# Stack loads in the projection stage or in attention: one change to a four-layer vision tower

## The chip, the cores and the metric

The kernel runs on one core of a Trainium2 chip. The metric is the device time of one execution in microseconds (us); the time before is the median of three runs. Instructions and their times come from a hardware profile of one execution.

## The reference

A tower of four layers over 4 images of 513 tokens (a class token and 512 others), width 256, 16 heads of 16. Each layer is an attention block and a feed-forward block with residuals and layer norms. Layers 0, 1 and 3 have softmax attention, layer 2 has attention in segments, and layer 0 has a linear attention block as well. The change touches the softmax ones alone. There the reference computes, for each image and head,

```
q, k, v = x @ Wq.T + bq, x @ Wk.T + bk, x @ Wv.T + bv
S = q @ k.T / sqrt(16)          # layer 1: q, k rotated (rope), S + slope * distance (alibi)
out = softmax(S) @ v
x = x + out @ Wo.T + bo                     # layer 0: out @ Wo.T + bo alone
```

In layer 3 four heads share a key and a value head. In the text, "first layer" is layer 0 (`tok` weights; its class token is no key, so it has 512 keys), "middle layer" is layer 1 (`rope`, with alibi), "last layer" is layer 3 (`gqa`). The last two have 513 keys.

## The kernel before, in words

The program is a row of stages. A stage allocates its own buffers and semaphores, gives each engine its list of instructions, and ends with a barrier of all engines (`Stage.close`, L154). No engine starts the next stage before every engine has come to the end of its list, SyncE (SP), which issues most DMAs, among them.

A softmax layer has two such stages.

**Projection** (`stage_qkv`, L447). For each of 4 images: TensorE multiplies four blocks of 128 query or key rows (L503; in the middle layer also the rotated ones, L511) and five chunks of 114 tokens of values (L495), in the order of `ORDER`, L480. ScalarE and VectorE split each query or key block into three bf16 parts, so that their sum carries the precision of f32: ScalarE copies the block out of PSUM with its bias (L544) and makes part one (L549) and part two (L551), VectorE makes the rest (L590) and part three (L596). VectorE also takes the values out (L573). SP stores parts and values to DRAM (L618, L627) as they come. `parts_out` and `values_out` count these stores' landings.

**Attention** (`stage_attn`, L646). 16 units of 4 heads. Each unit needs a stack of queries and one of keys, 96 rows of 4 x 513 bf16 that hold the three parts in the repeats which make one matmul add up the products of parts, and its values. There are four stack buffers (`QS`, `KS`, index w) and two for values (`VG`, with `VL` and `KL` for the 513th key). A stack load is six DMAs (`load_qk`, L424): the parts repeated 3, 2 and 1 times. Eight more rows (96 to 104) of each stack carry the maxima: in `KS` these are one-hot rows that never change, written once a layer by ScalarE from the small tensor `hot` (L531), in `QS` they are written for each unit.

The work of units overlaps in steps (`steps`, L733, and `plan`, L750). Step -1 runs pass 1 of unit 0 alone: score matmuls (L874) whose row maxima VectorE takes (L1004), then the maxima are transposed into `QS` (L1026, L781, L1097). Step u runs pass 2 of unit u (scores with the maxima subtracted, L931, exponentials on ScalarE, L1092, times values, L844) and pass 1 of unit u + 1 among it. TensorE waits for a stack before pass 1 of its unit (L856) and for values before pass 2 (L921). In the middle layer VectorE adds alibi tables to the scores (L1000); GpSimd (POOL) makes them for each unit (L1105 to L1135) from tables that SP loads at the start of attention (L788 to L792). They lie in `ATW`, where the projection's weights were.

**What stands in common before.** `Stacks` (L384) allocates stacks, values buffers, `hot` and `over_rows` for both stages of a layer, with semaphores that live through the whole kernel, so that counts carry a base per layer. At its start the projection stage loads `hot` and `over_rows` (L608, L609), clears `KL` and `VL` (L556, L557), and ScalarE fills the one-hot rows of all four stacks before its first block:

```
e.wait_ge(hot_in, 32)
r0, r1 = ks.R0, ks.R0 + ks.RA
for w in range(ks.NW):
    e.activation(ks.KS[w][r0:r1, :, :], ks.hot[r0:r1, :, :].to_broadcast([ks.RA, GH, T]), ACT.Copy)
```

At its end SP issues, behind the last stores, the stacks and values of the first units, as soon as the stores of the first images have landed (L629 to L638):

```
ks.load_qk(e, 0, 0, 0)
e.wait_ge(values_zero, ks.number + 1)
e.wait_ge(values_out, ks.values_base + 16 * NV)
ks.load_v(e, 0, 0)
ks.load_qk(e, 0, 1, 1)
ks.load_v(e, 0, 1)
ks.load_qk(e, 1, 0, 2)
ks.load_qk(e, 1, 1, 3)
```

With `keep` (first and last layer) the stage does not wait for the remaining stores; attention's SP does so instead (L793 to L795). In the middle layer it waits at the end of the projection stage (L639 to L642). In attention, SP then loads the other units in a loop, each when its buffer is free (L797 to L810).

Of the kernel before, what the change touches and what calls it, by code (L numbers as in the profile page):

```python
# [26 lines left out]
P = 128  # L27
B = 4
# [10 lines left out]
NH = 16  # L39
# [39 lines left out]
def build(nc, a, out):  # L79
    ctx = ExitStack()  # L80
    with ctx:
# [35 lines left out]
        parts_out = [sem(f"parts_out{r}") for r in range(2)]  # L117
        values_out = sem("values_out")
        stack_loaded = [sem(f"stack_loaded{w}") for w in range(4)]
        values_loaded = [sem(f"values_loaded{r}") for r in range(2)]  # L120
        values_zero = sem("values_zero")
# [262 lines left out]
        class Stacks:  # L384

            NW = 4
            R0 = NSLOT * HD
            RA = 2 * GH
            NV = len(QCH)
            PART_DMA = 16 * NPART  # L390
            LD = 96

            def __init__(self, number, k0, keep):
                self.number, self.k0, self.keep = number, k0, keep
                self.KCH = [(c, min(P, T - c)) for c in range(k0, T, P)]
                self.over = self.KCH[-1][1] == 1
                self.VLD = 16 + 16 * GH * self.over
                self.mem = ExitStack()
                NC = len(self.KCH)
                self.QS = [self.sb(f"QS{w}", [P, GH, T], BF16) for w in range(self.NW)]  # L400
                self.KS = [self.sb(f"KS{w}", [P, GH, T], BF16) for w in range(self.NW)]
                self.VG = [self.sb(f"VG{r}", [P, NC - self.over, GH * VW]) for r in range(2)]
                self.KL = [self.sb(f"KL{r}", [P, GH, VW], BF16) for r in range(2)]
                self.VL = [self.sb(f"VL{r}", [P, GH * VW]) for r in range(2)]
                self.over_rows = self.sb("over_rows", [P, GH + 1])
                self.hot = self.sb("hot", [P, GH, 1])
                self.parts_base = 1 + number * B * self.PART_DMA
                self.values_base = 1 + number * B * 16 * self.NV
                self.loaded_base = number * (B * NG // self.NW) * self.LD
                self.v_loaded_base = Stacks.v_loaded_total  # L410
                Stacks.v_loaded_total += B * NG // 2 * self.VLD
                if keep:
                    self.own_parts(self.sb)

            v_loaded_total = 0

            def sb(self, name, shape, dt=F32):
                return self.mem.enter_context(nc.sbuf_tensor(f"layer{self.number}_{name}", shape, dt))

            def own_parts(self, sb):  # L420
                self.parts = [[sb(f"part{n}_{r}", [P, KB, T], BF16) for n in range(3)] for r in range(2)]
                self.vs = [sb(f"vs{c}", [TP, NH * VW]) for c in range(len(QCH))]

            def load_qk(self, e, i, r, w):  # L424
                for dst, src, many in ((self.QS, QSD, ((0, 1, 3), (1, 1, 2), (2, 1, 1))),
                                       (self.KS, KSD, ((0, 3, 1), (0, 2, 1), (0, 1, 1)))):
                    rows = src.rearrange("m b s (d g j) t -> (m b) s d g j t", d=HD, j=GH)[i, :, :, r]
                    p0 = 0
                    for s0, n, times in many:
                        p1 = p0 + n * times * HD  # L430
                        part = rows[s0:s0 + n] if times == 1 else rows[s0:s0 + 1].to_broadcast([times, HD, GH, T])
                        e.dma_start(dst[w][p0:p1, :, :], part.rearrange("s d j t -> s d (j t)")).then_inc(stack_loaded[w], 16)
                        p0 = p1

            def load_v(self, e, i, r):
                v = VD.rearrange("m b t c -> (m b) t c")
                c0, cn = self.KCH[0]
                full = len(self.KCH) - self.over
                e.dma_start(self.VG[r][0:cn, 0:full, :],
                            v[i, c0:c0 + full * cn, r * P:r * P + P].rearrange("(c t) f -> t c f", t=cn))\  # L440
                    .then_inc(values_loaded[r], 16)
                for j in range(GH * self.over):
                    e.dma_start(self.VL[r][VW * j + VW - 1:VW * j + VW, VW * j:VW * j + VW],
                                v[i, T - 1:T, r * P + VW * j:r * P + VW * j + VW]).then_inc(values_loaded[r], 16)


        def stage_qkv(layer, rope, ks):  # L447
# [195 lines left out]
            st.close()  # L643


        def stage_attn(k0, alibi, ks):  # L646

# [2299 lines left out]
```

## Time and profile before

| | us |
|---|---|
| median of 3 runs | 3442.72 (3434.38 to 3458.68) |
| the profiled execution | 3457.1 |
| its span, first to last instruction | 3455.3 |
| TensorE (PE) busy | 2492.4 (72%) |
| VectorE (DVE) busy | 1824.6 (53%) |
| ScalarE (ACT) busy | 1043.5 (30%) |
| GpSimd (POOL) busy | 544.1 (16%) |
| mean granted TensorE clock | 0.833 of full speed |

The profiled execution is one of many and lies near the slow end of the runs shown. Times in a timeline count from the start of the span. `PEld` is the loading of weights into TensorE. A name such as `DVEq` or `ACTq` as a releaser is the engine's sequencer: a count that it raised, not the end of an instruction. SP's issues stand with the time that SP took to issue, not with the transfer. `DMA share` is the mean busy share of 16 DMA engines. `PEclk` is the granted clock.

### The profile page before, as it was taken

Reading aid. Unit: us, or ns where it says so; the run is one execution under the profiler, and the core shown is the slowest. Engines: PE = TensorE matmul, PEld = TensorE weight load, DVE = VectorE, ACT = ScalarE, POOL = GpSimd, SP = SyncE. Lnnn points to the kernel's source line nnn. Section 1 sums busy time; section 2 is a strip of 40 time slices with the busy share of each in tenths; the row PEclk is TensorE's granted clock in tenths of the full one; section 3 lists DMA queues with packets and bytes.
Section 4 is the critical chain, followed back from the end, with each engine's and each line's share of the span. In section 5 each row is a group of like instructions: output and inputs, shape, how many; then the busy total and the mean of one; then the engine's idle time right before and its main releaser. Section 6 shows DMA issues by size and latency. Waiting matters only on the chain. (4 is left out here: it accounts for less than half of the span.)

```text
span 3455.3 us, 48318 instructions
## 1 busy us (share of the span) xinstructions
PE 2492.4 (72%) x13164; PEld 1406.5 (41%) x13165; DVE 1824.6 (53%) x4471; ACT 1043.5 (30%) x1906; POOL 544.1 (16%) x495
## 2 busy tenths in 40 slices
PE   5588868767528387878799995744597368888697
PEld 3233335544315123333466673423365233333354
DVE  2477745532235378877455553896122436666442
ACT  3255542211012034444322211112132224544343
POOL 0000000140130234444100000332401300000111
PEclk9799988788759668787899997876699586998898
DMA  6322103022233311110000002000211251221000
GB/s 199 95 57 51 40 22 123 26 71 75 63 120 88 91 25 38 37 37 19 25 1 1 0 1 98 0 0 20 77 61 47 75 146 29 50 46 31 4 0 25
DMA packets 137642, 174.09 MB, mean 50 GB/s; under 512 B 20102, under 2 KB 120118, under 8 KB 136470
## 3 DMA queue, kind: packets, MB, share of 16 engines
q1 hardware_dynamic: 111702, 143.94, 14.8%
q0 software_dynamic: 13824, 16.93, 1.8%
q10 hardware_dynamic: 11968, 11.54, 1.0%
q8 instruction: 58, 0.95, 0.1%
q14 instruction: 90, 0.74, 0.1%
HBM read 108.21 MB, written 64.05 MB: 50 GB/s over the span
## 5 line engine op out<-in xcount | busy, mean ns | idle before, releaser
L1092 ACT ACTIVATE stage_E<-stage_S 128x513 f32<-128x513 f32 x800 | 470.6, 600 | 573.8 <-PE stage_S L931 294.2
L874 PE MATMUL stage_slot<-layer_KS,layer_QS 96*128 96x512 bf16 x768 | 351.7, 459 | 201.0 <-DVEq L950 80.2
L1004 DVE TENSOR_REDUCE stage_mx<-stage_slot 128x1 f32<-128x512 f32 x512 | 327.9, 686 | 66.2 <-PE stage_slot L874 61.2
L931 PE MATMUL stage_S<-layer_QS,layer_KS 104*128 104x257 bf16 (+1 forms) x1536 | 324.0, 303 | 18.5 <-ACT stage_E L1092 14.1
L844 PE MATMUL stage_AV<-stage_E,layer_VG 128*32 128x257 f32 (+1 forms) x3072 | 281.9, 456 | 14.8 <-ACT stage_E L1092 13.9
L2261 PE MATMUL stage_gu<-stage_xT,FW 128*128 128x342 f32 x816 | 255.4, 457 | 0.0
L874 PEld LDWEIGHTS stage_slot<-layer_KS,layer_QS 96*128 96x128 bf16 x768 | 79.7, 104 | 425.9 <-DVE stage_mx L1004 140.7
L1000 DVE CUSTOM_DVE_ANT_0 stage_scr<-stage_slot,stage_G 128x512 f32<-128x512 f32 x256 | 172.3, 687 | 58.9 <-PE stage_slot L874 34.9
L931 PEld LDWEIGHTS stage_S<-layer_QS,layer_KS 104*128 104x128 bf16 x1536 | 133.6, 104 | 153.8 <-issue 61.0
L2261 PEld LDWEIGHTS stage_gu<-stage_xT,FW 128*128 128x128 f32 x816 | 156.0, 193 | 68.6 <-issue 3.5
L301 PE MATMUL stage_tr<-ident,stage_ln_xn 114*128 114x114 f32 x144 | 33.1, 406 | 208.0 <-DVE stage_ln_xn L226 207.9
L1135 POOL TENSOR_SCALAR stage_G<-ATW,stage_SL 128x969 f32<-128x969 f32 x64 | 173.6, 2713 | 13.4 <-POOL stage_G L1135 7.3
L1064 DVE SCALAR_TENSOR_TENSOR stage_S<-ATW,stage_SL,stage_S 128x513 f32<-128x513 f32 (+3 forms) x256 | 140.0, 553 | 43.8 <-PE stage_S L931 38.7
L2278 PE MATMUL stage_py<-FW,stage_h 128*114 128x256 f32 x612 | 150.1, 381 | 11.1 <-DVE stage_ya L2429 11.1
L2088 PE MATMUL stage_bk<-FW,stage_hT 128*128 x416 | 112.6, 409 | 56.0 <-issue 38.9
L2441 DVE TENSOR_TENSOR stage_h<-stage_sg,stage_gu 128x342 f32<-128x342 f32 x102 | 52.0, 510 | 175.7 <-ACT stage_sg L2330 175.6
L2131 POOL DMA_INDIRECT stage_XN<-y_slots,stage_pos x72 | 82.9, 1151 | 390.9 <-DMA y_slots<-stage_ys 369.6
L2061 PE MATMUL stage_bk<-FW,stage_xT 128*128 x352 | 137.9, 543 | 5.1 <-issue 4.1
L362 POOL TENSOR_TENSOR H<-H,stage_tmp 114x256 f32 x72 | 52.4, 727 | 549.0 <-DVE stage_tmp L351 544.8
L2330 ACT ACTIVATE stage_sg<-stage_gu 128x342 f32<-128x342 f32 x102 | 46.6, 457 | 298.9 <-PE stage_gu L2261 298.7
L503 PE MATMUL stage_pq<-XT,ATW 128*128 x384 | 99.4, 409 | 46.8 <-ACTq L534 35.6
L495 PE MATMUL stage_pv<-ATW,stage_xb 128*114 128x512 f32 (+1 forms) x240 | 113.5, 600 | 22.1 <-DVE stage_vs L573 13.5
(300 smaller groups left out, 4009.1 us busy)
## 6 DMA issues: line engine op xcount, KB each, us to landing
layer_VG<-v_rows SPq DMA_DIRECT2D x48, 256.0 KB
stage_xs<-x_slots SPq DMA_DIRECT2D x44, 256.0 KB, 2.8
y_slots<-stage_ys ACTq DMA_DIRECT2D x44, 256.0 KB, 2.2
x_slots<-stage_zero SPq DMA_DIRECT2D x1, 10240.0 KB, 33.2
layer_QS<-q_parts SPq DMA_DIRECT2D x48, 192.4 KB
layer_KS<-k_parts SPq DMA_DIRECT2D x48, 192.4 KB
v_rows<-layer_vs SPq DMA_DIRECT2D x32, 228.0 KB
FW<-in_L_w SPq DMA_DIRECT2D x3, 2304.0 KB, 20.6
```

Source lines behind the costliest of these rows:

```text
L495: m = e.matmul(pv[n % 2][0:qn, :], xb[:, kb, q0:q0 + qn], ATW[:, kb, 512:1024], start=kb == 0, stop=kb == KB - 1)
L844: m = e.matmul(AV[VW * j:VW * j + VW, W0 + h0:W0 + h0 + hw], VG[r][0:cn, c, VW * j:VW * j + VW], E[(r * NC + c) % 2 * GH + j][0:cn, h0:h0 ...
L874: e.matmul(ps[0:qn, :], QS[w1][0:R0, j, q0:q0 + qn], KS[w1][0:R0, j, K0:K0 + 512], start=True, stop=True).then_inc(slot_ready, 1)
L931: m = e.matmul(tile[0:cn, W0 + h0:W0 + h0 + hw], KS[w][0:R1, j, c0:c0 + cn], QS[w][0:R1, j, h0:h0 + hw], start=True, stop=True)
L1000: e.tensor_tensor_reduce(scr[n % 2][0:qn, :], ps[0:qn, :], G1[0:qn, j, C0 - q0:C0 - q0 + 512], 1.0, -BIG, ALU.add, ALU.max, mx[0:qn, i, j, ...
L1004: e.tensor_reduce(mx[0:qn, i, j, 0:1], ps[0:qn, :], AX.X, ALU.max).then_inc(slot_used, 1)
L1064: e.scalar_tensor_tensor(out=v, in0=D2[0:cn, C0:C0 + T - c0], scalar=SL[r][0:cn, j:j + 1], in1=v, op0=ALU.mult, op1=ALU.add).then_inc(sa_r ...
L1092: e.activation(E[(r * NC + c) % 2 * GH + j][0:cn, :], S2[(r * N2 + s) % 2][0:cn, W0:W0 + T], ACT.Exp, scale=HD ** -0.5).then_inc(e_ready, 1)
L1135: e.tensor_scalar(G1[:, j, :], D1[:, :], SL[r1][:, j:j + 1], None, ALU.mult)\
L2061: m = e.matmul(o, xT[r][:, kb, g, :], FW1[:, kb, bass.ds(col, GW)], start=kb == 0, stop=kb == KB - 1)
L2261: m = e.matmul(gu[slot][g][:, 0:CW], FW1[:, kb, w0:w0 + P], xT[r][:, kb, :], start=kb == 0, stop=kb == KB - 1)
L2278: m = e.matmul(y, hb[(r * NX + x) % 2][b][:, TP * j:TP * j + TP], FW2[:, x * NHB + b, :], start=b == 0, stop=b == NHB - 1)
```

## The change

`Stacks` and the semaphores that outlive stages are gone. Each stage has its own buffers. The projection stage ends with its stores and a wait for all of them, in all three layers; it has no one-hot rows to fill, nothing to clear and no loads at its end. Attention loads `hot` and `over_rows` itself, then the stacks of units 0 to 3 and the values of units 0 and 1; its VectorE clears `KL` and `VL`, its ScalarE fills the one-hot rows. TensorE and VectorE wait for that fill (`kh_ready`) before its first use only. The alibi tables of the middle layer are loaded right behind the first stack. The loop for later units is as before. The core of the diff:

```diff
-        class Stacks:
...
-        def stage_qkv(layer, rope, ks):
+        def stage_qkv(layer, rope):
...
-            if not ks.keep:
-                ks.own_parts(st.sb)
-            parts, vs = ks.parts, ks.vs
+            parts = [[st.sb(f"part{n}_{r}", [P, KB, T], BF16) for n in range(3)] for r in range(2)]
             xb = st.sb("xb", [P, KB, T])
+            vs = [st.sb(f"vs{c}", [TP, NH * VW]) for c in range(len(QCH))]
...
                 @block.scalar
                 def _(e):
-                    e.wait_ge(hot_in, 32)
-                    r0, r1 = ks.R0, ks.R0 + ks.RA
-                    for w in range(ks.NW):
-                        e.activation(ks.KS[w][r0:r1, :, :], ks.hot[r0:r1, :, :].to_broadcast([ks.RA, GH, T]), ACT.Copy)
                     e.wait_ge(attn_loaded[layer], 48)
...
                 @block.vector
                 def _(e):
-                    for r in range(2):
-                        e.memset(ks.KL[r][:, :, :], 0.0)
-                        m = e.memset(ks.VL[r][:, :], 0.0)
-                    m.then_inc(values_zero, 1)
...
-                    hot, over_rows = ks.hot, ks.over_rows
-                    e.dma_start(hot[ks.R0:ks.R0 + ks.RA, :, :], a["hot"][P - ks.R0 - ks.RA:P - ks.R0]).then_inc(hot_in, 16)
-                    e.dma_start(over_rows[:, :], a["over_rows"]).then_inc(hot_in, 16)
...
                     for r in range(2):
-                        e.wait_ge(parts_out[r], ks.parts_base + 2 * SLOT_DMA)
-                    ks.load_qk(e, 0, 0, 0)
-                    e.wait_ge(values_zero, ks.number + 1)
-                    e.wait_ge(values_out, ks.values_base + 16 * NV)
-                    ks.load_v(e, 0, 0)
-                    ks.load_qk(e, 0, 1, 1)
-                    ks.load_v(e, 0, 1)
-                    ks.load_qk(e, 1, 0, 2)
-                    ks.load_qk(e, 1, 1, 3)
-                    if not ks.keep:
-                        for r in range(2):
-                            e.wait_ge(parts_out[r], ks.parts_base + B * SLOT_DMA)
-                        e.wait_ge(values_out, ks.values_base + B * 16 * NV)
+                        e.wait_ge(half[r], B * SLOT_DMA + 1)
+                    e.wait_ge(v_out, B * 16 * NV + 1)
             st.close()
...
-        def stage_attn(k0, alibi, ks):
+        def stage_attn(k0, alibi):
...
                 @block.sync
                 def _(e):
+                    e.dma_start(hot[R0:R1, :, :], a["hot"][P - R0 - RA:P - R0]).then_inc(hot_ready, 16)
+                    e.dma_start(over_rows[:, :], a["over_rows"]).then_inc(hot_ready, 16)
...
+                    load_qk(0, 0, 0, 0)
                     if alibi:
                         e.dma_start(D1[:, :], a["alibi_q"]).then_inc(tables_in, 16)
...
-                    for r in range(2):
-                        e.wait_ge(parts_out[r], ks.parts_base + B * ks.PART_DMA)
-                    e.wait_ge(values_out, ks.values_base + B * 16 * ks.NV)
...
+                    load_qk(1, 0, 1, 1)
+                    if over:
+                        e.wait_ge(own, 2)
+                    load_v(0, 0, 0)
+                    load_v(1, 0, 1)
+                    load_qk(2, 1, 0, 2)
+                    load_qk(3, 1, 1, 3)
                     with e.Fori(0, NU // NW - 1) as i:
...
                 @block.tensor
                 def _(e):
                     e.sem_inc(e_used, 2)
+                    e.wait_ge(own, 2)
...
                                 if s == 0:
                                     e.wait_ge(slot_used, 2 + n0)
-                                    e.wait_ge(values_loaded[r], ks.v_loaded_base + VLD * (pair + 1))
+                                    if isinstance(u, int) and u == 0:
+                                        e.wait_ge(kh_ready, NW)
+                                    e.wait_ge(v_loaded[r], VLD * (pair + 1))
...
                 @block.vector
-                    e.memset(ML[:, :, :], 0.0).then_inc(own, 2)
+                    e.memset(ML[:, :, :], 0.0)
...
+                    for r in range(2):
+                        e.memset(KL[r][:, :, :], 0.0)
+                        e.memset(VL[r][:, :], 0.0).then_inc(own, 1)
+                    e.wait_ge(hot_ready, 32)
...
                                 if over:
-                                    e.wait_ge(stack_loaded[w1], ks.loaded_base + LD * (quad + (1 if w == NW - 1 else 0) + 1))
+                                    e.wait_ge(loaded[w1], LD * (quad + (1 if w == NW - 1 else 0) + 1))
+                                    if isinstance(u, int) and u == -1:
+                                        e.wait_ge(kh_ready, NW)
...
                 @block.scalar
                 def _(e):
                     e.sem_inc(e_ready, 2)
                     e.sem_inc(ou_ready, 2)
+                    e.wait_ge(hot_ready, 32)
+                    for w in range(NW):
+                        e.activation(KS[w][R0:R1, :, :], hot[R0:R1, :, :].to_broadcast([RA, GH, T]), ACT.Copy).then_inc(kh_ready, 1)
```

The six DMAs of a stack load, their order and their sources are the same in both kernels.

## Rows read from the trace of the kernel before

**Rows 1.** TensorE timeline, starts of attention: start us, us, engine, line, what [idle before <-releaser]
```profile
132.45 1.01 PE L874 MATMUL stage_slot<-layer_KS,layer_QS 96*128 96x512 bf16 x2 [25.98 <-DVEq L950]
...
148.68 0.61 PE L931 MATMUL stage_S<-layer_QS,layer_KS 104*128 104x257 bf16 x2 [1.11 <-ACT layer_QS L1097]
...
1194.15 1.22 PE L874 MATMUL stage_slot<-layer_KS,layer_QS 96*128 96x512 bf16 x2 [20.83 <-DVE stage_mx L1000]
...
2845.33 1.01 PE L874 MATMUL stage_slot<-layer_KS,layer_QS 96*128 96x512 bf16 x2 [27.51 <-DVEq L950]
```

**Rows 2.** SyncE queue timeline at the seams of the first, middle and last layer
```profile
105.80 2.25 SPq L627 DMA_DIRECT2D v_rows<-layer_vs  x3
...
108.31 2.63 SPq L432 DMA_DIRECT2D layer_QS<-q_parts  x3
...
129.47 1.64 SPq L432 DMA_DIRECT2D layer_KS<-k_parts  x3
...
1144.94 1.82 SPq L627 DMA_DIRECT2D v_rows<-stage_vs  x3
...
2817.14 2.29 SPq L627 DMA_DIRECT2D v_rows<-layer_vs  x3
```

**Rows 3.** GpSimd timeline, middle layer, first slope instruction
```profile
1188.77 0.38 POOL L1105 TENSOR_SCALAR stage_slopes<-stage_slopes 128x64 f32<-128x64 f32 x1 [69.18 <-DMA stage_DL<-in_alibi_over]
```

**Rows 4.** ScalarE timeline, projection stages of the middle and last layer
```profile
1039.05 0.63 ACT L549 ACTIVATE stage_part<-stage_xf 128x513 bf16<-128x513 f32 x1
...
2743.42 7.31 ACT L531 ACTIVATE layer_KS<-layer_hot 8x2052 bf16<-8x2052 f32 x4 [2.94 <-DMA layer_over_rows<-in_over_rows]
```

**Rows 5.** TensorE timeline, first batches of projection, and a later batch
```profile
31.69 5.78 PE L503 MATMUL stage_pq<-XT,ATW 128*128 x16 [31.69 <-ACTq L534]
...
50.96 1.93 PE L495 MATMUL stage_pv<-ATW,stage_xb 128*57 128x512 f32 x4 [0.66 <-DVE layer_vs L573]
...
2743.60 6.61 PE L503 MATMUL stage_pq<-XT,ATW 128*128 x16 [3.89 <-ACTq L534]
...
2762.87 1.93 PE L495 MATMUL stage_pv<-ATW,stage_xb 128*57 128x512 f32 x4 [0.66 <-DVE layer_vs L573]
...
2809.83 1.89 PE L503 MATMUL stage_pq<-XT,ATW 128*128 x8
...
2811.56 3.60 PE L495 MATMUL stage_pv<-ATW,stage_xb 128*114 128x512 f32 x8
```

**Rows 6.** VectorE timeline, starts of the projection stages
```profile
26.70 0.11 DVE L556 MEMSET layer_KL<- 128x64 uint32 x1 [24.52 <-PEq L155]
...
1034.17 0.70 DVE L587 TENSOR_TENSOR stage_xf<-stage_xf,stage_rot 128x513 f32<-128x513 f32 x1
...
2741.44 0.11 DVE L556 MEMSET layer_KL<- 128x64 uint32 x1 [3.19 <-PEq L155]
```

**Rows 7.** VectorE timeline, last layer, a wait for landed values
```profile
2792.07 0.69 DVE L573 TENSOR_TENSOR layer_vs<-stage_pv,ROWS 114x512 f32<-114x512 f32 x1 [0.37 <-DMA v_rows<-layer_vs]
```

**Rows 8.** SyncE queue timeline, value stores of the middle and last layer
```profile
1117.46 1.81 SPq L627 DMA_DIRECT2D v_rows<-stage_vs  x3
...
2781.91 2.40 SPq L627 DMA_DIRECT2D v_rows<-layer_vs  x3
```

**Rows 9.** stretches: us, busy PE PEld DVE ACT POOL, PEclk, DMA share, GB/s
```profile
144.00:145.00 1.00, 0.57 (x8) 0.14 (x4) 0.82 (x3) 0.00 (x0) 0.00 (x0) 0.50 0.00 0
...
180.00:181.00 1.00, 1.00 (x11) 0.32 (x11) 0.96 (x2) 0.39 (x1) 0.00 (x0) 1.00 0.13 53
...
181.50:182.00 0.50, 0.50 (x9) 0.15 (x8) 0.50 (x2) 0.48 (x1) 0.00 (x0) 1.00 0.04 16
...
1125.00:1126.00 1.00, 1.00 (x6) 0.90 (x5) 0.69 (x1) 0.19 (x1) 0.00 (x0) 1.00 0.08 28
...
1173.00:1177.00 4.00, 0.32 (x1) 0.00 (x0) 0.00 (x0) 0.00 (x0) 0.00 (x0) 0.50 0.93 259
```

**Rows 10.** SyncE queue timeline, first layer, query stack load inside attention
```profile
171.25 2.25 SPq L432 DMA_DIRECT2D layer_QS<-q_parts  x3
```

More of the change, by code:

```diff
@@ L381, in _ @@
                         prefetch(e)
-        class Stacks:
[L386 to L444, printed above, removed]
@@ L471, in stage_qkv @@
             p3_ready = st.sem("p3_ready")
-            hot_in = st.sem("hot_in")
+            half = [st.sem(f"stack_out{r}") for r in range(2)]
             xb_ready = st.sem("xb_ready")
@@ L655, in stage_attn @@
             nk = T - k0
-            KCH, over = ks.KCH, ks.over
+            KCH = [(c, min(P, T - c)) for c in range(k0, T, P)]
             NC = len(KCH)
+            over = KCH[-1][1] == 1
             N2 = (NC - over) * GH + over
@@ L675, in stage_attn @@
             OWN = 3
-            R0, RA, NW = ks.R0, ks.RA, ks.NW
+            R0 = NSLOT * HD
+            RA = 2 * GH
             R1 = R0 + RA
+            NW = 4
             MT = ((0, 2), (2, NQ))
-            QS, KS, VG, KL, VL = ks.QS, ks.KS, ks.VG, ks.KL, ks.VL
-            over_rows = ks.over_rows
+            QS = [st.sb(f"QS{w}", [P, GH, T], BF16) for w in range(NW)]
+            KS = [st.sb(f"KS{w}", [P, GH, T], BF16) for w in range(NW)]
+            VG = [st.sb(f"VG{r}", [P, NC - over, GH * VW]) for r in range(2)]
+            KL = [st.sb(f"KL{r}", [P, GH, VW], BF16) for r in range(2)]
+            VL = [st.sb(f"VL{r}", [P, GH * VW]) for r in range(2)]
             E = [st.sb(f"E{n}", [P, T]) for n in range(2 * GH)]
@@ L691, in stage_attn @@
             ML = st.sb("ML", [P, 2, GH])
+            over_rows = st.sb("over_rows", [P, GH + 1])
+            hot = st.sb("hot", [P, GH, 1])
             slot = [st.psum(f"slot{r}", [P, 512]) for r in range(2)]
@@ L708, in stage_attn @@
             C0 = QCH[-1][0]
+            loaded = [st.sem(f"loaded{w}") for w in range(NW)]
+            v_loaded = [st.sem(f"v_loaded{r}") for r in range(2)]
             slot_ready = st.sem("slot_ready")
@@ L717, in stage_attn @@
             m_ready = st.sem("m_ready")
+            hot_ready = st.sem("hot_ready")
+            kh_ready = st.sem("kh_ready")
             own = st.sem("own")
@@ L810, in _ @@
                     load_v(NU - 1, NU // 2 - 1, 1)
-                LD = ks.LD
-                VLD = ks.VLD
+                LD = 96
+                VLD = 16 + 16 * GH * over
                 @block.tensor
@@ L2731, in _ @@
                 prefetch_ffn(0, "L0")(e)
-                for s in (*parts_out, values_out):
-                    e.sem_inc(s, 1)
                 e.wait_ge(const_loaded, 48)
@@ L2752, in build @@
         none = lambda e: None
-        ks = Stacks(0, 1, True)
-        stage_qkv(0, False, ks)
-        stage_attn(1, False, ks)
-        ks.mem.close()
+        stage_qkv(0, False)
+        stage_attn(1, False)
         stage_project(1024, 512, True, none)
@@ L2767, in build @@
         stage_norm()
-        ks = Stacks(1, 0, False)
-        stage_qkv(2, True, ks)
-        stage_attn(0, True, ks)
-        ks.mem.close()
+        stage_qkv(2, True)
+        stage_attn(0, True)
         stage_project(1024, 512, False, none)
@@ L2784, in build @@
         stage_norm()
-        ks = Stacks(2, 0, True)
-        stage_qkv(4, False, ks)
-        stage_attn(0, False, ks)
-        ks.mem.close()
+        stage_qkv(4, False)
+        stage_attn(0, False)
         stage_project(1024, 512, False, none)
```

56 lines of the change are left out of this document (37 added, 19 removed).

## The prediction

> **What bounds the kernel now.** I read the page's table of slices first, to find the three softmax layers, and then the timelines of the engines at the seams between their projection stage and their attention stage, since the change touches nothing else. On TensorE's timeline the first score matmul of the first layer stands behind 25.98 us of idleness, that of the last layer behind 27.51 us, and in the middle layer the second pair of score matmuls, the first that needs a table, behind a further 20.83 us [rows 1]. Nothing computes there. The queue timeline of SyncE (SP) says why: its last store of values ends at 105.80 + 2.25 = 108.05, at 108.31 it begins the stack loads, and the last of them is issued at 129.47 + 1.64 = 131.11; the first matmul follows 1.3 us later [rows 1, 2]. The barrier between the stages waits for SP to get through its list, so 23 us of issuing stand on the path, though attention's first pass needs one stack of the four. In the middle layer GpSimd (POOL) starts its slope tables only at 1188.77, when the last alibi table has landed behind those stacks [rows 3].
>
> A second cost lies at the start of each projection stage: ScalarE fills the one-hot rows of the four key stacks, 7.31 us, before its first share of the projection [rows 4]. TensorE's first matmul waits for ScalarE too in the first and last layer (its releaser is ACTq) [rows 5].
>
> **The start of the projection stage.** The change takes the one-hot fill and its two loads from here.
>
> - First layer: VectorE begins at 26.70 [rows 6]; TensorE would start some 0.4 us later, at 27.1, instead of 31.69. From there I rebuild the first batch: 16 matmuls in 5.78 us as before, then four groups at 1.73 us each (2811.56 - 2809.83), then two value chunks in 3.60 us and a wait of 0.7 for VectorE, 4.3, to the start of the fifth value chunk: the pace of an undisturbed batch [rows 5]. That chunk starts at 27.1 + 5.8 + 6.9 + 4.3 = 44.1, not 50.96: 6.9 us.
> - Last layer: 2741.4 + 0.4 + 6.6 + 6.9 + 4.3 = 2759.7, not 2762.87 [rows 5, 6]: 3.2 us.
> - Middle layer: VectorE bounds this stage and its rotation is ready at 1034.17 + 0.70 = 1034.87, while ScalarE takes it up at 1039.05 [rows 4, 6]: with 0.1 us of handover 4.1 us.
>
> Sum 14.2 us. Bounds: the lower is zero, if the first batch has slack that I don't see; the upper is 22, the whole fill in each of three layers. Near the sum I allow 4 us either way.
>
> **The seam.** Removed ahead of the barrier: the 24 DMAs of four stacks and two of values (ten in the layers with a 513th key). Added: the stage now waits until its own stores have landed, and attention issues the two one-hot loads and then the stacks, first stack first. For each layer I count from the end of the last value store.
>
> - Landing of the stores. VectorE once waited for a batch's values until 2792.07, and their issue had ended at 2781.91 + 2.40 = 2784.31: 7.8 us [rows 7, 8]. In the middle layer traffic faded (share 0.08) within 1125 to 1126, against an issue that ended at 1119.27: at most 6.7 us [rows 8, 9]. I take 7.8 and 6.5.
> - The barrier: 1.3 us, as before [rows 1, 2].
> - Two small issues: 0.6 us each, by three stores in 1.82 us [rows 2]: 1.2.
> - The first stack's load. Inside attention one load of 2 x 96 rows of 4104 bytes (788 KB) begins to issue at 171.25 [rows 10], and the traffic after it runs thin (share 0.13) to 181 and dies at about 181.5 (share 0.04) [rows 9]: 10.3 us. This is the term I trust least.
>
> So the first matmul stands at 7.8 + 1.3 + 1.2 + 10.3 = 20.6 us after the last store. Before it was 132.45 - 108.05 = 24.4 in the first layer and 2845.33 - 2819.43 = 25.9 in the last [rows 1, 2]: gains of 3.8 and 5.3 us.
>
> Middle layer: the five alibi loads follow the first stack instead of all four. They are 128 x (969 + 969 + 513 + 64 + 16) x 4 bytes = 1.30 MB; from 1173 to 1177 the queues moved 259 GB/s [rows 9], so 5.0 us. POOL starts 6.5 + 1.3 + 1.2 + 10.3 + 5.0 = 24.3 us after the last store, not 1188.77 - 1146.76 = 42.0 [rows 2, 3]: 17.7 us. Sum 26.8 us.
>
> What moves and costs nothing: the fill of 7.31 us now runs on ScalarE at the start of attention. It is done about 10 us after the barrier and is first read by the score matmuls of step 0 and by the maxima copy just before, some 16 us after the first matmul (148.68 - 132.45) [rows 1]; the first pass covers it, and without that cover it would cost 7 us in each layer. The four memsets of the last-key buffers, the first of them 0.11 us [rows 6], run while the loads are in flight. The second stack and the values must be there at that same step 0: the second lands 10.3 us behind the first and the values (256 KB each) about 1 us apiece after it, a slack of some 4 us. Stacks three and four come 21 and 31 us after the first; they are needed a step apart, later than that. SP's in-order list makes the next values' load wait behind all this issuing, but in the first layer that pair came only 39 us after the first matmul [rows 10].
>
> Two rules of the Trainium skill speak here. "DMA: Bandwidth & Descriptors", section "Rules for kernel authors", advises to issue a DMA early, compute, and wait late. By that the change is wrong: it exposes 11.5 us in each layer. The rows differ: nothing computed while these loads were issued [rows 1, 2]. The same page, "Anatomy of one DMA", fits a DMA, on the path that GpSimd issues, as 2.0 us and bytes at 436 GB/s; that would be 3.8 us for the stack, not 10.3, and the gain 60 us, not 41.
>
> **Sum.** 14.2 + 26.8 = 41.0 us. The profiled execution took 3457.1 us (span 3455.3), which is 14.4 above the median of the runs shown; it would go to about 3416. The same saving off the median 3442.72 is 3402.
>
> **Rivals.**
> - Forecast, both gains: 0.70. For it speaks that both waits are idle engines with a named releaser.
> - B, seam only: the first batch of the projection is held by something else, and the 14 us are lost later in that stage. 3443 - 27 = 3416. Against it: later batches run without such a gap. 0.11.
> - C, the slower side: the queue doesn't finish the stacks in order. Attention's first matmul then waits until all four have drained, as they did from 108.31 to 144.0 (share 0.00 from there) [rows 2, 9]: 35.7 us instead of 10.3. Per layer 25.4 more in two layers, and in the middle one 42.0 (all stacks and tables, 1188.77 - 1146.76) instead of 15.3, so 26.7: 77 us. 3443 - 41 + 77 = 3479. It decides where the first stack needs more than 24 us (41 / 3 + 10.3). Against it: the load of rows 10 ended as a whole within 10.3 us, and stores and values of each stage come through in turn. 0.06.
> - D, the first stack at the full rate of rows 9: 788 KB at 259 GB/s is 3.0 us, 22 us more gain, 3380. Against it is the thin tail at share 0.13, which is 2 of 16 engines. The Trainium skill's fit above would land close by; its section "Why a DMA increments its semaphore by 16 and not by 1" has a copy run on as many engines as divide its outer dimension, which for the copies here with an outer 3 or 2 means 3 or 2, and the trace agrees by that share. 0.04.
> - E, step 0 starves: second stack or values come late, some 5 us per layer beyond the slack. 3443 - 41 + 15 = 3417. 0.06.
> - F, the early loads were cover after all: what held the barrier was not SP, so it comes no sooner, and the exposed 1.2 + 10.3 us per layer stay: 3443 - 14 + 35 = 3464. Against it: the fixed 1.3 us between SP's last issue and the first matmul. This is how the Trainium skill's "Rules for kernel authors" ("DMA: Bandwidth & Descriptors") would come true. 0.03.
>
> **Range and chances.** The terms bound the forecast at gains of 28 to 54 us (start 10 to 18; seam 27, plus or minus 3 per layer for the landing and the load). Runs of the kernel before lie between 3434.38 and 3458.68, so 10 us either way for the median: 3379 to 3425. This takes in B, D and E. One per cent is 34 us, about what a measurement can tell from no change. The forecast passes that in some four of five cases, 0.56; D adds 0.04, B and E 0.04: faster 0.64. C gives 0.05 slower. The rest, 0.31, is within one per cent.
>
> **What would show it.** In the changed kernel the first matmul of each projection stage should come within 1 us of the barrier; from the last value store to the first score matmul I expect 19 to 22 us in the first and last layer; POOL's first slope table some 24 us after the middle layer's last store; and no idle TensorE over 2 us at step 0. A first score matmul 40 us after the store would be C; a pause at step 0, E; a projection stage of unchanged length, B.

## The result, and the profile after

| | before | after |
|---|---|---|
| median, us (runs) | 3445.2 (4) | 3407.75 (4) |
| ratio to before, 95% interval | | 0.9879 (0.9836 to 0.9921) |
| a second timing of the changed kernel, 6 runs | 3448.03 | 3404.53, ratio 0.9874 (0.9845 to 0.9902) |
| profiled execution (span), us | 3457.1 (3455.3) | 3403.11 (3401.3) |
| mean granted clock in it | 0.833 | 0.845 |

The change saves 37 to 44 us, 1.2 to 1.3%; 41 were forecast. TensorE's timeline after (start, us, engine, line, what, idle before and its releaser), to be held against [rows 1, 5]:

```profile
26.96 6.75 PE L435 MATMUL stage_pq<-XT,ATW 128*128 x16 [26.96 <-ACTq L462]
...
44.77 1.93 PE L427 MATMUL stage_pv<-ATW,stage_xb 128*57 128x512 f32 x4 [0.73 <-DVE stage_vs L497]
...
123.83 1.01 PE L827 MATMUL stage_slot<-stage_KS,stage_QS 96*128 96x512 bf16 x2 [24.25 <-DMA stage_KS<-k_parts]
...
140.06 1.04 PE L886 MATMUL stage_S<-stage_QS,stage_KS 104*128 104x257 bf16 x4 [1.11 <-ACT stage_QS L1061]
...
1153.91 1.01 PE L827 MATMUL stage_slot<-stage_KS,stage_QS 96*128 96x512 bf16 x2 [23.79 <-DMA stage_KS<-k_parts]
...
1163.14 1.22 PE L827 MATMUL stage_slot<-stage_KS,stage_QS 96*128 96x512 bf16 x2 [8.22 <-DVE stage_mx L958]
...
2806.57 1.01 PE L827 MATMUL stage_slot<-stage_KS,stage_QS 96*128 96x512 bf16 x2 [22.95 <-DMA stage_KS<-k_parts]
```

The idle time ahead of the first score matmul is nearly as long as before (24.25 for 25.98), but its releaser is another: a DMA, the key stack. The work itself stands earlier. Step 0 (L886) follows 16.2 us later with 1.11 us idle, as before. SyncE's queue after, for [rows 2], and GpSimd's first slope instruction, for [rows 3]:

```profile
98.92 2.49 SPq L551 DMA_DIRECT2D v_rows<-stage_vs  x3
109.56 0.30 SPq L712 DMA_DIRECT2D stage_hot<-in_hot  x1
...
110.32 2.39 SPq L727 DMA_DIRECT2D stage_QS<-q_parts  x3
...
119.71 7.72 SPq L727 DMA_DIRECT2D stage_QS<-q_parts  x3
...
1128.85 2.40 SPq L551 DMA_DIRECT2D v_rows<-stage_vs  x3
1137.86 0.30 SPq L712 DMA_DIRECT2D stage_hot<-in_hot  x1
...
1138.93 1.99 SPq L727 DMA_DIRECT2D stage_QS<-q_parts  x3
...
2782.93 2.14 SPq L551 DMA_DIRECT2D v_rows<-stage_vs  x3
2792.45 0.30 SPq L712 DMA_DIRECT2D stage_hot<-in_hot  x1
...
2793.22 2.00 SPq L727 DMA_DIRECT2D stage_QS<-q_parts  x3
```
```profile
1157.76 0.38 POOL L1069 TENSOR_SCALAR stage_slopes<-stage_slopes 128x64 f32<-128x64 f32 x1 [54.29 <-DMA stage_DL<-in_alibi_over]
```

From the end of the last value store (101.41, 1131.25, 2785.07) this gives, forecast in brackets:

| us | first | middle | last |
|---|---|---|---|
| landing and barrier, to the first small issue | 8.2 (9.1) | 6.6 (7.8) | 7.4 (9.1) |
| small issues | 0.8 (1.2) | 1.1 (1.2) | 0.8 (1.2) |
| first stack, issue to first score matmul | 13.5 (10.3) | 15.0 (10.3) | 13.3 (10.3) |
| first score matmul | 22.4 (20.6) | 22.7 | 21.5 (20.6) |
| GpSimd's tables | | 26.5 (24.3) | |

A second profile of the changed kernel gives 12.8, 14.1 and 13.1 us for the first stack, 21.5, 21.9 and 21.8 to the first score matmul, and 25.9 to GpSimd's tables, so these figures move by up to 1 us from one execution to another.

The profiled executions lie 54 us apart, more than the medians. Only 35 of it stands in the stages that the change touches: step 0 comes 8.6 us sooner in the first layer (from the start of the span), and 17.4 and 8.9 us sooner in the middle and the last, counted from the start of the projection stage. Some 15 us more lie in the last layer's attention behind step 0, where the instructions are the same in both kernels. Stretches of it, before and then after (us, busy PE PEld DVE ACT POOL, PEclk, DMA share, GB/s):

```profile
2845.00:3232.00 387.00, 327.72 (x2608) 137.95 (x2610) 250.07 (x559) 184.26 (x304) 0.00 (x0) 0.85 0.16 36
```
```profile
2806.60:3178.00 371.40, 308.03 (x2603) 131.25 (x2607) 249.01 (x554) 183.97 (x304) 0.00 (x0) 0.92 0.18 42
```

VectorE and ScalarE are busy for the same time, TensorE for 20 us less at a granted clock of 0.92 for 0.85. That is how these two executions differ, and it can't be put down to the change: over twelve profiles of these kernels the mean granted clock of the first 371 us of this stretch lay anywhere from 0.85 to 0.94, at 0.89 in the second profile of the changed kernel and at 0.93 in that of the kernel before with the fill alone moved.

### The profile page after: what moved, and what is told of

Same layout as the page of the kernel before. It is cut to its first block and busy times, and to the rows that moved or that the text cites. A ratio compares the mean times of both kernels' runs of the same rounds, so it can differ in the third digit from the quotient of the medians.

```text
span 3401.3 us, 48325 instructions
## 1 busy us (share of the span) xinstructions
PE 2460.4 (72%) x13164; PEld 1397.7 (41%) x13165; DVE 1823.5 (54%) x4471; ACT 1046.4 (31%) x1909; POOL 543.9 (16%) x495
## 5 line engine op out<-in xcount | busy, mean ns | idle before, releaser
L827 PE MATMUL stage_slot<-stage_KS,stage_QS 96*128 96x512 bf16 x768 | 341.1, 445 | 183.6 <-DMA stage_KS<-k_parts 71.0
L886 PE MATMUL stage_S<-stage_QS,stage_KS 104*128 104x257 bf16 (+1 forms) x1536 | 315.8, 297 | 18.0 <-ACT stage_E L1056 13.6
L797 PE MATMUL stage_AV<-stage_E,stage_VG 128*32 128x257 f32 (+1 forms) x3072 | 272.9, 443 | 15.0 <-ACT stage_E L1056 14.0
L827 PEld LDWEIGHTS stage_slot<-stage_KS,stage_QS 96*128 96x128 bf16 x768 | 78.5, 103 | 406.1 <-DVE stage_mx L962 139.1
L886 PEld LDWEIGHTS stage_S<-stage_QS,stage_KS 104*128 104x128 bf16 x1536 | 132.1, 103 | 147.8 <-issue 59.4
L1099 POOL TENSOR_SCALAR stage_G<-ATW,stage_SL 128x969 f32<-128x969 f32 x64 | 173.5, 2711 | 13.3 <-POOL stage_G L1099 8.1
L2242 PEld LDWEIGHTS stage_py<-FW,stage_h 128*114 128x114 f32 x612 | 107.5, 178 | 51.9 <-DVE stage_ya L2393 12.6
```

What stands on the lines that cost most here:

```text
L797: m = e.matmul(AV[VW * j:VW * j + VW, W0 + h0:W0 + h0 + hw], VG[r][0:cn, c, VW * j:VW * j + VW], E[(r * NC + c) % 2 * GH + j][0:cn, h0:h0 ...
L827: e.matmul(ps[0:qn, :], QS[w1][0:R0, j, q0:q0 + qn], KS[w1][0:R0, j, K0:K0 + 512], start=True, stop=True).then_inc(slot_ready, 1)
L886: m = e.matmul(tile[0:cn, W0 + h0:W0 + h0 + hw], KS[w][0:R1, j, c0:c0 + cn], QS[w][0:R1, j, h0:h0 + hw], start=True, stop=True)
L1099: e.tensor_scalar(G1[:, j, :], D1[:, :], SL[r1][:, j:j + 1], None, ALU.mult)\
L2242: m = e.matmul(y, hb[(r * NX + x) % 2][b][:, TP * j:TP * j + TP], FW2[:, x * NHB + b, :], start=b == 0, stop=b == NHB - 1)
```

## The experiments

Times are medians; "before" beside each group was 3443.49 (21 runs), 3448.03 (17) and 3450.6 (11). The ratio is that to before.

**The fill alone moved** (kernel before).

```diff
 def _(e):   # ScalarE, projection
-    e.wait_ge(hot_in, 32)
-    r0, r1 = ks.R0, ks.R0 + ks.RA
-    for w in range(ks.NW):
-        e.activation(ks.KS[w][r0:r1, :, :], ks.hot[r0:r1, :, :].to_broadcast([ks.RA, GH, T]), ACT.Copy)
     e.wait_ge(attn_loaded[layer], 48)
...
             e.activation(parts[qk][1][:, m, :], rest[r][:, :], ACT.Copy).then_inc(p2_ready, 1)
+    e.wait_ge(hot_in, 32)
+    r0, r1 = ks.R0, ks.R0 + ks.RA
+    for w in range(ks.NW):
+        e.activation(ks.KS[w][r0:r1, :, :], ks.hot[r0:r1, :, :].to_broadcast([ks.RA, GH, T]), ACT.Copy)
```

> The kernel before with one edit: ScalarE's one-hot fill moves from the start of the projection stage to the end of ScalarE's list in that stage; the loads of all stacks stay ahead of the barrier. Theory (two separate gains): the start gain alone. In the first layer the first projection matmul comes near 27.0 us instead of 31.7 and the fifth value chunk near 45 instead of 51; the first score matmul still comes 24.4 us after the last value store in the first layer and 25.9 in the last. Time 8 to 14 us under the kernel before. Rival (seam only): the start gives nothing, same time as before. Rival (a changed clock makes the gain): no shift at the seams that stays, time anywhere within 15 us of before.

Measured: 3428.55, ratio 0.9952 (0.9929 to 0.9975), some 16 us by the ratio and 15 between the medians, above the 8 to 14 expected, though the interval reaches down to 9. TensorE's timeline of this kernel:

```profile
27.73 6.01 PE L503 MATMUL stage_pq<-XT,ATW 128*128 x16 [27.73 <-ACTq L530]
...
44.80 1.93 PE L495 MATMUL stage_pv<-ATW,stage_xb 128*57 128x512 f32 x4 [0.73 <-DVE layer_vs L573]
...
125.64 1.01 PE L874 MATMUL stage_slot<-layer_KS,layer_QS 96*128 96x512 bf16 x2 [26.02 <-DVEq L950]
```

The start is that of the changed kernel; the seam is that of before (125.64 less the store's end at 101.07: 24.6; 25.0 and 25.1 in the other two layers, GpSimd's tables 41.9). The last store ends 7.0, 2.1 and 3.8 us sooner than before, 12.8 in all, counted as in the part on the start below. The start gain exists by itself; B falls.

**The fill put back** (changed kernel, on scratch buffers).

```diff
 def _(e):   # ScalarE, projection
+    e.wait_ge(hot_in, 32)
+    for w in range(4):
+        e.activation(khd[w][96:104, :, :], hotd[96:104, :, :].to_broadcast([8, GH, T]), ACT.Copy)
     e.wait_ge(attn_loaded[layer], 48)
```

> The changed kernel with one addition: a fill of the same size (4 times 8 x 2052), onto scratch buffers that nobody reads, and its two loads stand again at the start of ScalarE's list in the projection stage. Theory (two separate gains): the seam's gain alone. First projection matmul at 31.7 us again, from the last value store to the first score matmul 22.4 us as in the changed kernel; time 8 to 14 us over the changed kernel, some 22 to 27 under the kernel before. Rival (start only): as slow as the kernel before. Rival (seam only, the start worth nothing): as fast as the changed kernel.

Measured: 3425.12, ratio 0.9952 (0.9930 to 0.9975), some 16 us under before, less than the 22 to 27 expected. First projection matmul at 31.95, first score matmul 22.3, 22.1 and 21.7 us after the last store: the start of before, the seam of the changed kernel. The two halves, 0.48% each, make 0.96%; the whole was measured at 1.21 and 1.26. Within the intervals they add up; whether the 9 to 10 us between are more than noise, these runs can't tell.

**The changed kernel again**, as a control of the second group:

> The changed kernel itself, unedited, as a control beside the other kernels of this group: 1.0 to 1.4% under the kernel before. If it lies within 0.7% instead, the two separate gains of 0.48% each from the start and from the seam don't add up, and part of the first measurement was a better clock.

Measured: 3404.53, ratio 0.9874 (0.9845 to 0.9902): the first measurement stands.

**The tables last** (changed kernel, middle layer's order undone).

```diff
                     load_qk(0, 0, 0, 0)
-                    if alibi:
-                        e.dma_start(D1[:, :], a["alibi_q"]).then_inc(tables_in, 16)
...
                     load_qk(1, 0, 1, 1)
...
                     load_qk(3, 1, 1, 3)
+                    if alibi:
+                        e.dma_start(D1[:, :], a["alibi_q"]).then_inc(tables_in, 16)
...
```

> The changed kernel with one part undone: in the middle layer SyncE issues the alibi tables behind all four stacks and the two values, as the kernel before did, not behind the first stack. Theory (the middle layer's gain comes from the order of the tables): GpSimd starts 40 to 46 us after the last value store in place of 26.5, the second pair of score matmuls waits with it, and the time is 13 to 18 us over the changed kernel; first and last layer unchanged at 22 us. Rival (the gain comes from the earlier barrier alone): GpSimd's start moves, the time by less than 5 us.

Measured: 3425.88, ratio 0.9940 (0.9915 to 0.9965): 21 us over the changed kernel of its group, more than expected. GpSimd and TensorE of this kernel; the last value store ended at 1140.53:

```profile
1190.29 0.38 POOL L1069 TENSOR_SCALAR stage_slopes<-stage_slopes 128x64 f32<-128x64 f32 x1 [79.24 <-DMA stage_DL<-in_alibi_over]
```
```profile
1161.66 1.01 PE L827 MATMUL stage_slot<-stage_KS,stage_QS 96*128 96x512 bf16 x2 [22.27 <-DMA stage_KS<-k_parts]
...
1195.68 1.22 PE L827 MATMUL stage_slot<-stage_KS,stage_QS 96*128 96x512 bf16 x2 [33.00 <-DVE stage_mx L958]
```

The tables start 49.8 us after the store, later than before the change (42.0), since the stacks ahead of them are now issued later too. So the order of these five loads is worth more than the rest of the seam together, which is 6.4 us in the first and last layer (24.4 to 22.4 and 25.9 to 21.5).

**The first stack alone on the queue** (changed kernel).

```diff
                     load_qk(0, 0, 0, 0)
+                    e.wait_ge(loaded[0], LD)
                     if alibi:
```

> The changed kernel with one wait more: SyncE issues the tables, the second stack and all that follows only when the first stack has landed. Theory (the load took 13.4 us at the seam and 10.3 inside attention because the transfers issued behind it share its engines): the first stack lands 10 to 11 us after its issue, and the first score matmul comes 2.5 to 3.5 us sooner in the first and last layer, up to 5 sooner in the middle one; the tables start later by their issue and latency, so that GpSimd starts some 26 us after the last store, as now. The total is within 6 us of the changed kernel, unless the second stack then comes too late for step 0, which would show as idle TensorE there. Rival (the load is long by itself at the seam): it stays at 13 us and everything behind it comes later by 4 to 8 us a layer.

Measured: 3392.48, ratio 0.9868 (0.9837 to 0.9899); by the ratio not to be told from the changed kernel, as expected (the medians of its group stand at 0.9852). Its first score matmuls come 11.8, 11.4 and 10.9 us after the stack's issue, not 13.5, 15.0 and 13.3 (12.8, 14.1 and 13.1 in the second profile): the transfers behind it take the 1.0 to 3.6 us, most where the tables follow. GpSimd's tables start 25.6 us after the store, about as without this wait.

```profile
110.23 2.39 SPq L730 DMA_DIRECT2D stage_QS<-q_parts  x3
112.69 2.41 SPq L730 DMA_DIRECT2D stage_KS<-k_parts  x3
121.93 1.94 SPq L730 DMA_DIRECT2D stage_QS<-q_parts  x3
```

The third line is the second stack, issued at 121.93 when the first had landed; TensorE started at 122.01. Its tail is as thin as inside attention [rows 9], a share of 0.10 at 41 GB/s:

```profile
118.00:122.00 4.00, 0.00 (x0) 0.02 (x1) 0.00 (x0) 0.86 (x1) 0.00 (x0) 0.50 0.10 41
```

**No outer dimension of 3 or 2** (changed kernel).

```diff
-    for dst, src, many in ((QS, QSD, ((0, 1, 3), (1, 1, 2), (2, 1, 1))),
+    for dst, src, many in ((QS, QSD, ((0, 1, 1),) * 3 + ((1, 1, 1),) * 2 + ((2, 1, 1),)),
...
-    part.rearrange("s d j t -> s d (j t)")
+    part.rearrange("s d j t -> (s d) (j t)")
```

> The changed kernel with the stack loads cut another way: every repeat of a query part is a DMA of its own (16 rows), and the key parts are given as one list of 48, 32 and 16 rows, so that no DMA has an outer dimension of 3 or 2; nine DMAs in place of six, the same bytes. Theory (the first load is long because two of its DMAs run on 3 and two on 2 of the 16 engines): DMA share above 0.5 during the load, the first stack's load takes 5 to 8 us instead of 13.4, the first score matmul comes 15 to 17 us after the last value store instead of 22; 5 to 8 us gained in each of three layers, 15 to 25 in all. Rival (the number of descriptors or the fixed latency sets the load): the load stays at 12 us or more, and the time is that of the changed kernel or, with three more issues ahead, 2 us more per layer.

Measured: 3386.04, ratio 0.9834 (0.9806 to 0.9861), some 0.4% or 15 us under the changed kernel by the ratios, the low end of the 15 to 25 expected; the two intervals overlap, so the size is less sure than the trace. The load takes 7.15 us (110.43 to 117.58) in place of 13.5, and 7.2 in the two other layers; first score matmuls stand 15.2, 15.1 and 14.9 us after the store. TensorE's first score matmul and stretches of this load:

```profile
117.58 1.01 PE L827 MATMUL stage_slot<-stage_KS,stage_QS 96*128 96x512 bf16 x2 [17.71 <-DMA stage_KS<-k_parts]
```
```profile
112.00:114.00 2.00, 0.00 (x0) 0.00 (x0) 0.00 (x0) 2.00 (x2) 0.00 (x0) 0.50 0.53 125
114.00:116.00 2.00, 0.00 (x0) 0.00 (x0) 0.00 (x0) 2.00 (x2) 0.00 (x0) 0.50 0.82 207
```

The same bytes at 0.82 of the engines: the long load of the forecast was a matter of how the copies are cut. "DMA: Bandwidth & Descriptors" of the Trainium skill, section "Why a DMA increments its semaphore by 16 and not by 1", has the number of engines go by the outer dimension; this run agrees, with a share of 0.82 where the outer dimensions are 16, 32 and 48, for one of 0.10 to 0.13 in the tail of the loads that have 3 and 2 among them.

**Two stacks and the values early** (kernel before with the late fill; `image` is the body of the loop over images, and the last two lines stand in attention, behind the tables).

```diff
-                    with e.Fori(0, B) as b:
+                    def image(b):
...
+                    with e.Fori(0, 2) as b:
+                        image(b)
                     for r in range(2):
-                        e.wait_ge(parts_out[r], ks.parts_base + 2 * SLOT_DMA)
+                        e.wait_ge(parts_out[r], ks.parts_base + SLOT_DMA)
                     ks.load_qk(e, 0, 0, 0)
+                    image(2)
...
-                    ks.load_v(e, 0, 0)
                     ks.load_qk(e, 0, 1, 1)
+                    ks.load_v(e, 0, 0)
                     ks.load_v(e, 0, 1)
-                    ks.load_qk(e, 1, 0, 2)
-                    ks.load_qk(e, 1, 1, 3)
+                    image(3)
...
+                    ks.load_qk(e, 1, 0, 2)
+                    ks.load_qk(e, 1, 1, 3)
```

> The kernel before with the late fill, and its loads neither at the seam nor behind it: the first stack is issued when the last store of image 1 has been issued, the second stack and both values behind those of image 2, stacks three and four by attention itself. SyncE then ends its list with the last value store. Theory (what cost was the issuing ahead of the barrier, not loading early): the first score matmul comes 2 to 4 us after the last value store in the first and last layer, and 9 to 11 in the middle one, where the stage must still wait for its stores; GpSimd's tables start 13 to 17 us after that store. Gain over the changed kernel about 19 + 11 + 18 = 48 us, 30 to 52, so 3355 to 3380. Rival (early loads delay the stores behind them on the same queue): the projection stage becomes 5 to 15 us longer in each layer, and half of the gain or more is lost; time 3380 to 3410.

Measured: 3363.8, ratio 0.9776 (0.9748 to 0.9804); again, in the third group:

> The kernel with early loads in six DMAs, a second time: see the one with nine. 3360 to 3375 expected; SyncE's stores of images 2 and 3 in the first and last layer again held for 3 to 5 us each behind the early loads.

3366.39, ratio 0.9764 (0.9740 to 0.9789). TensorE starts 1.44 us after the last store in first and last layer, and 7.45 in the middle, where GpSimd starts 13.4 after it. But the last store of the first layer ends at 111.48, not 101.41, and the projection stage of the last layer is some 9 us longer too (82.8 us from its start to the end of the last store, 73.3 in the changed kernel); that of the middle layer is not. So the rival's delay is there in two layers of three, but not its price: the time is 3364, not 3380 to 3410. TensorE's first score matmul and SyncE's queue in the first layer of this kernel:

```profile
112.92 1.01 PE L880 MATMUL stage_slot<-layer_KS,layer_QS 96*128 96x512 bf16 x2 [8.51 <-DVEq L956]
```
```profile
88.69 3.83 SPq L432 DMA_DIRECT2D layer_QS<-q_parts  x3
92.56 1.35 SPq L432 DMA_DIRECT2D layer_KS<-k_parts  x3
93.95 0.97 SPq L439 DMA_DIRECT2D layer_VG<-v_rows  x2
95.11 5.22 SPq L618 DMA_DIRECT2D q_parts<-layer_part  x3
100.37 3.04 SPq L627 DMA_DIRECT2D v_rows<-layer_vs  x2
103.59 3.36 SPq L618 DMA_DIRECT2D k_parts<-layer_part  x3
106.99 4.49 SPq L627 DMA_DIRECT2D v_rows<-layer_vs  x3
```

Behind the loads the stores in threes take 5.22, 3.36 and 4.49 us to issue; in the changed kernel the same three took 1.52, 1.45 and 2.49. The second profile has 5.85, 2.80 and 5.96.

**The same, in nine DMAs** (early loads, cut as two experiments above).

> The same early loads, cut into nine DMAs without outer dimensions of 3 or 2. Theory: the loads are hidden, so it makes no difference at the seams (first score matmul within 1 us of the kernel with six DMAs); time within 8 us of that kernel. Rival (the long loads on few engines delay the stores, as above): this one is 5 to 20 us faster than that. Second rival (more issues of SyncE, nine in place of six, delay the stores): 2 to 6 us slower.

Measured: 3358.8, ratio 0.9752 (0.9727 to 0.9777), some 45 us under the changed kernel. By the medians this is 5 us under the one with six, which fits the theory and the first rival alike. The queue of this kernel in the same place:

```profile
82.53 4.78 SPq L432 DMA_DIRECT2D layer_QS<-q_parts  x6
87.36 1.35 SPq L432 DMA_DIRECT2D layer_KS<-k_parts  x3
88.75 0.97 SPq L439 DMA_DIRECT2D layer_VG<-v_rows  x2
90.63 1.42 SPq L618 DMA_DIRECT2D q_parts<-layer_part  x3
92.10 2.18 SPq L627 DMA_DIRECT2D v_rows<-layer_vs  x2
96.54 1.97 SPq L618 DMA_DIRECT2D k_parts<-layer_part  x3
98.55 4.08 SPq L627 DMA_DIRECT2D v_rows<-layer_vs  x3
```

The first two stores in threes issue in 1.42 and 1.97 us again, the last in 4.08 (2.00 in the second profile), and it ends at 102.63. A second timing:

> The kernel with early loads in nine DMAs, a second time, beside the one with six. Its trace had the last value store of the first and last layer 8.9 and 7.5 us sooner than with six DMAs, and all else alike, so 14 to 17 us less are expected, while the two medians of the first timing lay 5 us apart. Theory (only run-to-run spread stands between): over both timings together 10 to 17 us under the kernel with six. Rival (the time is given back later): 5 us or less again.

3357.89, ratio 0.9740 (0.9714 to 0.9766). Both times it is 0.24% under the one with six, 8 us, between the theory's 10 to 17 and the rival's 5. The intervals are as wide as that, so whether part is given back stays open.

**The first table early** (in the kernel with early loads in nine DMAs). To make room, `GL` was put into the projection's weights, where it reaches over two columns of the output weights, so that two columns of that layer's output projection are taken with other weights.

> The kernel with early loads in nine DMAs, and in the middle layer also the first alibi table and the slopes loaded at the start of the projection stage into memory of their own (the other two tables stay late, in the projection's weights, whose place they take). Theory (GpSimd's start in the middle layer waits for the tables' issue and landing, 6 us of the 14.3 after the last store): GpSimd starts 7.5 to 8.5 us after the last value store, the second pair of score matmuls and step 0 come 5 to 7 us sooner; 5 to 7 us under the same kernel without it. Rival (step 0 then waits for the two late tables or for VectorE): the start moves, step 0 by less than 2 us.

Measured: 3360.83, ratio 0.9740 (0.9713 to 0.9767), no difference to the kernel without it. GpSimd starts 7.1 us after the store, but its second step waits for VectorE, which waits for the late tables:

```profile
1119.27 0.19 POOL L1136 COPY stage_SO<-stage_slopes_over 128x1 f32<-128x1 f32 x1 [0.16 <-POOL stage_SL L1133]
1122.97 2.72 POOL L1148 TENSOR_SCALAR stage_G<-layer_D,stage_SL 128x969 f32<-128x969 f32 x1 [3.51 <-DVEq L968]
```

Step 0 comes 34.3 us after the store in place of 38.3: 4 us, between what the theory and the rival gave, and less than the timing can tell.

## Why the prediction was right

**The mechanism held.** The barrier was held by SyncE's issuing, the first pass needs one stack, and the tables were behind three more: with no loads between the last store and the barrier, TensorE starts 1.44 us after that store in the first and last layer, and with the tables put last again their start goes back to 49.8 us. Of the prediction's rivals F, C and E are out: the barrier comes 6.6 to 8.2 us after the last store, the first score matmul 22.4 and 21.5 us after it (19 to 22 were named) and not 40, and step 0 has 1.11, 1.25 and 1.11 us idle in the three layers. The third stack is held on the queue for 7.72 us (119.71), which nobody waits for. D falls for this kernel, but what it claimed to be possible, a load at many engines, came true once the copies were cut otherwise, though at 7.15 us and not at 3.0.

**The seam, 26.8 forecast, 21.9 in the trace** (2.0, 15.5, 4.4 for 3.8, 17.7, 5.3). The mis-sized term is the first stack's load, 10.3 taken from a load with nothing behind it; at the seam the next stack or the tables follow at once, and it takes 13.3 to 15.0 (12.8 to 14.1 in the second profile). With the followers held back it took 10.9 to 11.8, which leaves 0.6 to 1.5 us unexplained. Landing, barrier and small issues were set 1.3 to 2.1 us too long and gave part of it back. The middle layer, where the tables move up, carries 15.5 of the 21.9.

**The start, 14.2 forecast, 13.0 in the trace.** First layer: the last store ends 108.05 - 101.41 = 6.6 us sooner (6.9 forecast). Last layer: from GpSimd's copy at the stage's start (2741.68 and 2711.81) to the last store's end 77.75 and 73.26, 4.5 us (3.2). Middle layer: the first batch gained what was forecast and more, 31.51 us from its first matmul to its fifth value chunk before and 26.46 after, 5.05 (4.1). Most of it is a wait of 2.93 us in the kernel before and the lower clock behind it (0.55), where eight matmuls took 3.46 us that take 1.89 in the changed kernel:

```profile
1043.24 3.46 PE L511 MATMUL stage_pr<-XT,ATW 128*128 x8 [2.93 <-DVE stage_rot L583]
```

But the whole stage gained 1.9. The batches behind the first, before, after, in the second profile of the changed kernel, and in the changed kernel with no outer dimension of 3 or 2, whose projection code is the same:

```profile
1058.40:1085.88 27.48, 23.08 (x84) 15.24 (x84) 16.40 (x26) 5.06 (x8) 1.04 (x1) 1.00 0.38 96
1085.88:1116.20 30.32, 25.93 (x84) 16.90 (x84) 16.40 (x26) 5.07 (x8) 1.04 (x1) 0.89 0.33 87
```
```profile
1039.75:1068.75 29.00, 24.57 (x84) 15.45 (x85) 16.40 (x26) 5.06 (x8) 1.04 (x1) 0.92 0.32 91
1068.75:1100.09 31.34, 26.89 (x85) 17.01 (x85) 16.41 (x26) 5.06 (x8) 1.04 (x1) 0.86 0.29 84
```
```profile
1034.71:1063.58 28.87, 24.47 (x85) 15.43 (x85) 16.40 (x26) 5.07 (x8) 1.04 (x1) 0.92 0.31 91
1063.58:1095.01 31.43, 27.03 (x85) 17.06 (x85) 16.40 (x26) 5.07 (x8) 1.04 (x1) 0.86 0.28 84
```
```profile
1038.70:1066.20 27.50, 23.10 (x85) 15.25 (x85) 16.42 (x26) 5.07 (x8) 1.04 (x1) 1.00 0.33 96
1066.20:1096.54 30.34, 25.92 (x84) 16.89 (x84) 16.40 (x26) 5.07 (x8) 1.04 (x1) 0.89 0.30 87
```

In the changed kernel one batch more ran at a lower granted clock (0.92 and 0.86 for 1.00 and 0.89), after TensorE had been idle for 3.48 us at the end of a batch, and took back 1.5 + 1.0 us; its second profile shows the same. The last kernel went on at 1.00 after the same 3.48 us of idleness, and its stage is 4.6 us shorter than that of before.

All the profiles together say how often. From GpSimd's copy at the stage's start to the last store's end the middle layer's projection stage takes 120.1 and 120.2 us with the fill at its start (before, and the fill put back). Without it, it takes 115.4 to 115.6 in five profiles, where the second batch ran at 1.00, and 117.8 to 119.9 in six, where that batch ran at 0.85 to 0.92; the changed kernel's own two are among the six. So the forecast 4.1 us were there in five profiles (4.5 to 4.7) and mostly lost in six (0.2 to 2.3). The prediction reckoned without the clock in this term; what decides it from one execution to the next stays open.

**Right for the sum, a little by luck.** Trace terms: 13.0 + 21.9 = 34.9 us, and 36.8 by the second profile of the changed kernel; medians: 37 and 44. Against the first trace the forecast of 41.0 was too high by 4.9 at the seam and 1.2 at the start, inside the bounds it named. At the seam it would have been further off if the landing had not been set too long where the load was set too short. That 41 lies between the two timings is luck in part: the traces show 35 to 37 us.

**The rule that spoke against the change** ("DMA: Bandwidth & Descriptors" of the Trainium skill, section "Rules for kernel authors": issue early, wait late) was right in substance: the two kernels with early loads beat both. The kernel before had its loads early only in name: they stood ahead of the barrier, behind the last stores, and while they were issued TensorE was idle for 26 us.

## What to carry to other kernels

Ask of a prefetch not whether it is issued early, but what computes while it is being issued, and which barrier waits for the issuer to get through its list. When loads move behind a barrier, put first what the first consumer needs, tables before the second buffer, and price a load with its followers on the queue. If loads ride on a queue of stores, cut them so that all engines carry them, or the stores behind wait.

## What the hardware showed beside this

The cost of an issue isn't fixed: in the changed kernel the three query DMAs of a stack took 2.0 to 2.4 us of SyncE for a layer's first stack, and 7.72 (7.15 in the second profile) for the first layer's third, when two stacks and the values had just been issued, and three stores took 1.5 us and, behind the early loads in six DMAs, 5.22. What holds SyncE there no run shows. The granted clock differs from execution to execution of one kernel: one run of the kernel before took 3454.11 us at a mean of 0.830, another 3432.72 at 0.843, half the size of the effect under study, so that a single pair of profiles can't size it. In the middle layer's projection stage the batch behind the same 3.48 us of idleness, at the same place of the same code, ran at a mean level of 1.00 in one profile and of 0.85 to 0.92 in four others (changed kernel twice, tables last, first stack alone). A value between the two levels (1.2 and 2.4 GHz, 0.5 and 1.0) is a stretch that holds both.
